# Whole matmul groups instead of single matmuls at two stage starts, and one more butterfly group on GpSimd

**Trace summary.** One profiled execution on the slowest core, in us unless ns is written; L12 is line 12 of the kernel. 1 busy time (PEld: TensorE's weight loads), 2 busy tenths in 40 slices (PEclk: granted clock), 3 DMA queues, 4 the chain that ended last, 5 costly groups with the idle time before them and its releaser, 6 DMA issues.

```text
span 3429.5 us, 33984 instructions; the slowest of 8 cores (3413.9 to 3429.5 us)
## 1 busy us (share of the span) xinstructions
PE 2445.5 (71%) x10119; PEld 1009.5 (29%) x10322; DVE 1069.3 (31%) x1669; ACT 523.8 (15%) x868; POOL 684.6 (20%) x839
## 2 busy tenths in 40 slices
PE   2227666689898967621687787829998788783899
PEld 0002222233333322200233333304433333331343
DVE  1865555412121210177313213180001213316300
ACT  0201111333333322211111111100001111110000
POOL 0330000022222210013212313141111313315111
PEclk9658888889999979955899999969999999997999
DMA  6012222223333322100566676728887676673798
GB/s 148 1 28 42 43 37 37 43 48 64 62 62 62 62 37 50 19 1 0 99 111 113 116 121 110 118 43 132 144 131 122 105 123 112 114 121 60 126 176 165
DMA packets 81136, 283.34 MB, mean 83 GB/s; under 512 B 9280, under 2 KB 13378, under 8 KB 80962
## 3 DMA queue, kind: packets, MB, share of 16 engines
q0 software_dynamic: 75584, 264.28, 47.0%
q1 hardware_dynamic: 5378, 16.88, 1.5%
HBM read 536.97 MB, written 8.39 MB: 159 GB/s over the span
## 4 chain that ended last, share of the span: by engine, by line
PE 58%; DVE 17%; issue 12%; ACT 5%; POOL 3%; DMA 2%; DVEq 1%; SPq 1%; another core or an unknown queue 1%; ACTq 0%; POOLq 0%
PE pb L870 13%; PE pb L790 12%; PE pb L796 11%; PE pb L538 8%; PE pb L658 3%; PE pb L441 3%; DVE f L820 2%; PE pb L449 2%; PE pb L824 1%; DVE f L377 1%; DVE lnxb L770 1%; DVEq L111 1%; DVE f L758 1%; DVE f L760 1%
## 5 line engine op out<-in xcount | busy, mean ns | idle before, releaser
L790 PE MATMUL pb<-xcv,wpool 128*128 128x512 bf16 x1977 | 469.2, 389 | 27.1 <-DMA wpool<-w 20.4
L280 POOL DMA_DIRECT2D wpool<-w x384 | 204.6, 533 | 1298.8 <-PE pb L790 487.0
L796 PE MATMUL pb<-xcv,wpool 128*128 128x512 bf16 x1975 | 452.5, 379 | 2.2
L870 PE MATMUL pb<-slotA,wpool 128*128 128x512 bf16 x1004 | 305.7, 385 | 141.1 <-DVE f L756 65.6
L820 DVE TENSOR_TENSOR f<-sq,pb 128x512 bf16<-128x512 bf16 x128 | 87.9, 687 | 865.7 <-PE pb L796 817.1
L538 PE MATMUL pb<-lnxb,wpool 128*128 128x512 bf16 x1504 | 344.2, 385 | 2.6 <-issue 0.8
L870 PE MATMUL pb<-lnxb,wpool 128*128 128x512 bf16 x1003 | 304.9, 384 | 1.3 <-issue 0.2
L790 PEld LDWEIGHTS pb<-xcv,wpool 128*128 128x128 bf16 x2016 | 192.7, 99 | 260.7 <-issue 47.8
L796 PEld LDWEIGHTS pb<-xcv,wpool 128*128 128x128 bf16 x2016 | 197.3, 98 | 237.8
L538 PEld LDWEIGHTS pb<-lnxb,wpool 128*128 128x128 bf16 x1536 | 149.5, 99 | 188.5 <-issue 19.5
L816 ACT ACTIVATE sq<-pb 128x512 bf16<-128x512 f32 x128 | 76.4, 597 | 722.9 <-PE pb L790 387.1
(11 more groups left out here) (169 smaller groups left out, 2418.5 us busy)
## 6 DMA issues: line engine op xcount, KB each, us to landing
wpool<-w POOLq DMA_DIRECT2D x384, 512.0 KB, 6.1
wpool<-wk POOLq DMA_DIRECT2D x32, 512.0 KB, 5.4
wpool<-wv POOLq DMA_DIRECT2D x32, 512.0 KB, 5.2
x_sb<-x SPq DMA_DIRECT2D x1, 8192.0 KB
wpool<-wq POOLq DMA_DIRECT2D x16, 512.0 KB, 8.2
wpool<-wg POOLq DMA_DIRECT2D x16, 512.0 KB, 6.2
wpool<-wo POOLq DMA_DIRECT2D x16, 512.0 KB, 5.2
out<-x_sb SPq DMA_DIRECT2D x16, 512.0 KB, 7.7
```

The costliest lines, as they stand in the source:

```text
L280: P.dma("gpsimd", lambda E, view=view, dram_ap=dram_ap: E.dma_start(out=view, in_=dram_ap), writes=[key], sem=f"GW{slot}")
L790: mm = E.matmul(pg[:, :], wv1[:, c * 128:(c + 1) * 128], lnx2_view(c, s), start=(c == 0), stop=(c == NCH - 1), skip_group_check=True)
L796: mm = E.matmul(pl[:, :], wv3[:, c * 128:(c + 1) * 128], lnx2_view(c, s), start=(c == 0), stop=(c == NCH - 1), skip_group_check=True)
L870: mm = E.matmul(po[:, :], wv[:, ci * 128:(ci + 1) * 128], hsb_view(c), start=(pos == 0), stop=(pos == FCH - 1), skip_group_check=True)
```

**Starting point.**

- time, median of 2 runs: 3430.67 us (3429.7 to 3431.64)
- the profiled execution: 3431.17 us, span 3429.5 us
- spans of the 8 cores: 3413.9 to 3429.5 us
- mean granted TensorE clock: 0.896 to 0.899 of full speed
- PE busy: 2445.5 us (71%)
- DVE busy: 1069.3 us (31%)
- POOL busy: 684.6 us (20%)
- chain that ended last: PE 58%, DVE 17%, issue 12%

**Computes.**

```python
x = x + attn(layernorm(x))          # attn: below
x = x + ffn(layernorm(x))

# attn: q, k, v = x @ Wq.T, x @ Wk.T, x @ Wv.T ; q, k normalized per head
#       gate = sigmoid(silu(conv(x)) @ gate_w.T + gate_b)
#       S_t = g * S_(t-1) + k_t * v_t ; out = gate * S * q
#       y = out @ Wo.T ; return layernorm(y) * ln_w + ln_b
# ffn:
up_gate = jnp.einsum('bsd,hd->bsh', x, W1)
up_lin = jnp.einsum('bsd,hd->bsh', x, W3)
hidden = jax.nn.silu(up_gate) * up_lin
hidden = fwht(hidden)                # Walsh-Hadamard transform over 8192
out = jnp.einsum('bsh,dh->bsd', hidden, W2)
```

**Change tried.** At the first Wo chunk (h = 0) the 16 matmuls were 16 planned operations, each reading its own chunk of the attention output; they become one operation of 16 matmuls, and the first of them reads all chunks of both halves. At the first FFN step (f = 0, in both halves) the 32 single matmuls of W1 and W3, alternating between two banks, become one group each; in half 0 the first waits for all chunks of both halves of the LayerNorm output. In the flush, GpSimd takes the groups that begin at 0, 4, 8 and 12 in place of 4, 8 and 12; VectorE has one group less.

```diff
-                    if h == 0:
-                        for c_ in range(NCH):
-                            P.op("tensor", lambda E, wv=wv, c_=c_, s=s, pbank=pbank: E.matmul(
-                                pbank[:, :], wv[:, c_ * 128:(c_ + 1) * 128], slotA_view(c_, s),
-                                start=(c_ == 0), stop=(c_ == NCH - 1), skip_group_check=True),
-                                reads=[kw, ("attnb", c_, s)], writes=[kbank])
-                    else:
-                        def mms(E, wv=wv, s=s, pbank=pbank):
...
-                        P.op("tensor", mms, reads=[kw], writes=[kbank])
+                    def mms(E, wv=wv, s=s, pbank=pbank):
+                        for c in range(NCH):
+                            mm = E.matmul(pbank[:, :], wv[:, c * 128:(c + 1) * 128], slotA_view(c, s),
+                                          start=(c == 0), stop=(c == NCH - 1), skip_group_check=True)
+                        return mm
+                    P.op("tensor", mms, reads=[kw] + (attn_all if h == 0 and s == 0 else []),
+                         writes=[kbank])
...
-                    if f == 0:
-                        for c_ in range(NCH):
-                            P.op("tensor", lambda E, wv1=wv1, c_=c_, pg=pg, s=s: E.matmul(
-                                pg[:, :], wv1[:, c_ * 128:(c_ + 1) * 128], lnx2_view(c_, s),
-                                start=(c_ == 0), stop=(c_ == NCH - 1), skip_group_check=True),
-                                reads=[kw1, ("lnx2", c_, s)], writes=[kpg])
-                            P.op("tensor", lambda E, wv3=wv3, c_=c_, pl=pl, s=s: E.matmul(
-                                pl[:, :], wv3[:, c_ * 128:(c_ + 1) * 128], lnx2_view(c_, s),
-                                start=(c_ == 0), stop=(c_ == NCH - 1), skip_group_check=True),
-                                reads=[kw3, ("lnx2", c_, s)], writes=[kpl])
-                    else:
-                        P.op("tensor", mg, reads=[kw1], writes=[kpg])
-                        P.op("tensor", ml, reads=[kw3], writes=[kpl])
+                    P.op("tensor", mg, reads=[kw1] + (lnx2_all if (f == 0 and s == 0) else []), writes=[kpg])
+                    P.op("tensor", ml, reads=[kw3], writes=[kpl])
...
                 pool_fl = [g_ for g_ in stC
-                           if g_[0] in (4, 8, 12) and not (set(g_) & ab_chunks)]
+                           if g_[0] in (0, 4, 8, 12) and not (set(g_) & ab_chunks)]
```

**Outcome.** The kernel needs nearly the same time, 0.44% less.

The changed kernel takes 3417.04 us (median of 11 runs) beside 3430.42 us for the kernel before (10 runs). The ratio is 0.9956, with a 95% interval of 0.9944 to 0.9967; that is 15.1 us less, between 11.3 and 19.2. (The medians count every run; the ratios here leave out runs in which the cores of one die went slower, so ratio and medians need not agree exactly.)

What follows compares the result with a forecast made beforehand. TensorE was taken to bound the Wo chunk and FFN starts, and to wait for VectorE in the flush. Terms: -16.2 - 4.2 - 4.5 + 9.2 = -15.7, from 3430.7 to 3415 us, range 3407 to 3423.

Steps and rivals of the forecast that it cites:

- The spacing of dependent matmuls: First Wo chunk: each matmul waits for the one before, 4 taking 2.78 us; as plain groups 27.2 us become 13.1.
- The clock: Chunk after the first Wo chunk: the clock will already be up there, 2.1 us more gained.
- FFN start, half 1: FFN start, token half 1: 32 interleaved matmuls and return take 12.8 us, two groups and return 8.6: -4.2 us.
- FFN start, half 0: FFN start, token half 0: waiting for the whole LayerNorm tail is nearly free; -4.5 us by estimate, with a shorter return.
- a shorter return: FFN start, half 0: a shorter return after the matmuls, counted within the estimated -4.5 us, no size of its own.
- Flush: Before W2: a fourth GpSimd group keeps VectorE slow, first W2 matmul at +16.7 instead of +12.1 us: +9.2 both halves.
- The rival of the forecast: Matmul groups gain nothing, held back by weights or clock, while the flush costs 9.2 us: 3440 us; no separate chance given.

**Why the prediction was right, and the term that was too large.**

The prediction said 3415 us, 15.7 less than before; measured were 3417.04 us, and by the ratio 15.1 less (11.3 to 19.2). That the two agree to within 1 us is in part luck: the stretches that the prediction named gave 12.7 us in the traces, and the rest came from stretches that it did not name. The main cause is one wait. The kernel before ran the first Wo chunk as 32 operations of one matmul, and since all 16 of a half write the same PSUM bank, each waited for TensorE's own previous matmul. With that wait taken away, the 32 operations left single and nothing else changed, the kernel took 3418.36 us (ratio 0.994), and the stretch from the first Wo matmul to the first FFN weight load, 392.2 us before, shrank by 16.0; with only these matmuls joined it shrank by 16.4 (3415.1 us, ratio 0.9938), and in the whole change by 16.2. It was forecast at 16.2.

**The spacing of dependent matmuls.** The claim was that each matmul waits for its predecessor and that 16 of them would fall from 0.73 us each to the pace of a plain group. At the half clock, four single matmuls span 2.78 us, a start every 0.73 us, and sixteen in a group that begins at that clock take 5.9 us. The Trainium skill, in "TensorE: Matmul & The Clock Gate", section "Single matmul latency", gives (219 + N) / 1.2 ns for one matmul on its own at the low clock. For N = 512 that is 609 ns, an estimate by that page; the measured spacing of 0.73 us is 0.12 us above that; what the 0.12 us are, no run here shows. For a stream the same page of the Trainium skill gives N / 1.2 ns in "Back-to-back issue gap", by which an estimate is 427 ns; the trace agrees, the groups at half clock start one every 0.43 us.

**The clock.** The prediction counted 2.1 us for a clock that would already be up for the second chunk. It was: the granted clock stood at 0.50, the 1.2 GHz level, through all of the slow chunk, with a pause after each matmul (four take 2.78 us, each of them busy for some 0.6 of its 0.73 us); with the pauses gone it was 0.81 on average over the same first 13 us, and 1.00 after, and the next group took 3.61 us where it had taken 5.73. So the wait cost twice, once by itself and once by the clock that stayed low.

**FFN start, half 1.** For the W1 and W3 matmuls of f = 0 joined into two groups the forecast was 4.2 us, measured were 4.3 on every core, from 12.6 to 8.3. Alternating between two banks had hidden a part of the same wait.

**FFN start, half 0: the step that failed.** The prediction held that waiting for the whole LayerNorm tail was nearly free, since it ended half a microsecond after the weights came, and put the gain at 4.5 us. It was 2.2 in the full change and 2.7 with the FFN part alone. The half microsecond had been read from one core, and from the arrival of the second weight block, W3: on that core TensorE's first weight load from W1's block stands 2.4 us earlier, and the group over W1 needs no other block. Counted from GpSimd's first weight load, the tail ends at 10.1 us on all cores, and the group that waits for it starts at 10.6; before, both weight blocks were in use at 8.0 to 8.6 us on five cores and at 9.5 to 9.8 on three, and the first block alone at 5.3 to 7.4 on all eight. On the core from which the term was read the gain was 3.8 us. With the groups as in the change but the first one waiting only for the LayerNorm chunks of its own half, the Hadamard matmul came 3.7 us earlier (16.9 instead of 20.6). So the wait for the whole tail costs 3.7 us, more than the 2.3 by which the term was too large. The forecast of a shorter return after the matmuls was right: ScalarE's table load of 1.28 us for Silu, which came after all but the last of the 32 matmuls, now runs beside the second group, and from TensorE's last weight load to the Hadamard matmul 1.8 us pass instead of 3.2.

**Flush: right in kind, a little small.** The flush is the butterfly work left in front of W2. The prediction gave VectorE 1.29 us per operation as long as GpSimd works there, and took from that 4.6 us more per half for one more group on GpSimd. Measured were 5.0, and 10.0 in both halves where 9.2 were forecast; with this part alone the gap in front of W2 grew by the same 5.0. The 0.4 us per half are a slip in the working: its new start of W2, 16.7 us, counts to the start of VectorE's last operation, the 12.1 us it is compared with to that operation's end, 0.41 us later. The two terms that were off, 2.3 and 0.8 us, make the forecast sum of 15.7 too large by 3 beside the 12.7 that the traces give. That GpSimd is what slows VectorE was shown by taking it away: with no flush group on GpSimd the fourth quarter of the first W2 chunk starts 21.5 us earlier in each half than after the change, and the kernel takes 3375.9 us, ratio 0.981 to the kernel before. The Trainium skill, in "SBUF — State Buffer", section "SBUF: two separate sides", says that the two engines share a port pair which one holds for a whole instruction while the other is blocked. The trace agrees in its order, the starts of the two engines' operations alternating every 1.29 us, VectorE's 0.24 us after GpSimd's, where VectorE alone starts one every 0.34 us.

**The rival of the forecast**, 3440 us with the flush's cost and no gain from the groups, did not happen: the groups that came next did not wait for weights, and the clock rose.

**What to carry to other kernels.**

Where a planner makes every matmul of an accumulation an operation of its own, look at whether it waits for its own engine: the per-chunk waits that were meant to start Wo early brought nothing, since the weights came last, and the own wait cost 16 us. A wait on more than is needed is best sized on all cores, from the stretch in which each core's data arrive. And before work is moved from VectorE to GpSimd, compare what GpSimd needs for it with the time for which it slows VectorE: here eight operations moved away cost 5 us, and of the three shares tried (three groups of the flush, four, or no group at all) the last was the fastest, by some 40 us against four.

**What the runs showed of the hardware that was not expected.**

- Single matmuls that each count up a semaphore cost nothing at the half clock if they do not wait: 16 that begin there take 5.67 us, and a joined group 5.69 in the same place. At the full clock they cost a little, 4.02 us for 16 where a joined group takes 3.63.
- In the kernel before, the last VectorE operation of the group in front of the flush took 3.95 us, and as long in the kernel after (its row is shown); with no flush group on GpSimd behind the weight loads the same operation took 0.41. What holds it was not tried by itself. Its 3.5 us would account for the gain of the kernel without GpSimd groups lying past the upper end of the 17 to 21 us expected per half, at 21.5.

```profile
2224.45 3.95 DVE L764 TENSOR_TENSOR lnxb<-f 128x512 bf16<-128x512 bf16 x1
2224.72 1.19 POOL L750 TENSOR_TENSOR qb<-slotA 128x512 bf16<-128x512 bf16 x1
```

- Alternating single matmuls between two banks hid the whole wait at the half clock (a start every 0.43 us, the pace of a group) but not at the full clock (most starts 0.34 us apart where a group has 0.22), so the same code costs more where TensorE is fast.
